# A two-layer graph network on one core: GpSimd scales and adds the sums by source for batches 2 to 7 of the nodes

## The chip, the cores and the metric

The kernel runs on one core of one Trainium2 chip. The metric is the device time of the whole program in microseconds (us). TensorE (PE) does the matrix products, VectorE (DVE), ScalarE (ACT) and GpSimd (POOL) work on tiles in SBUF, and SyncE (SP) issues transfers. GpSimd also issues the indirect transfers (gathers and scatters by index). The engines run side by side, each through its own list of instructions in order, and are tied together by semaphores.

## The reference

x holds 6250 nodes with 256 features; there are 106250 edges (source, destination, weight, type). Two layers follow one another.

```python
# layer 0: weighted mean over the edges, in both directions, half of the features each
msg_fwd = w * x[col, :128];  x_fwd = segment_sum(msg_fwd, row) / clip(deg_row, 1)
msg_bwd = w * x[row, 128:];  x_bwd = segment_sum(msg_bwd, col) / clip(deg_col, 1)
x = layernorm(x + concatenate([x_fwd, x_bwd]))
# layer 1: message per edge, gated relation rows, Clifford-linear maps
m = clifford_linear(h[src] * rel[type], msg_w, msg_b) * gate * norm
x = layernorm(x + clifford_linear(h + segment_sum(m, dst), upd_w, upd_b))
```

## The kernel before

The nodes lie in SBUF in 49 blocks of 128 (a node per partition), the tile `nodes` holding 256 columns for each. The program has four parts. **Forward**: the edges, sorted by destination, are taken in 220 groups of four tiles of 128; each group's weighted source rows are scattered to DRAM in the order of their sources. **Backward**: 220 groups more; GpSimd gathers rows of x, and the sums by destination are added into `acc0`, the sums by source into `src_sum` (which is the front of the tile `acc1`, so the profile calls it `acc`). **Middle stage**: the residual and the first normalisation of all nodes. **Edges of layer 1**: 220 groups again; GpSimd gathers rows of `scaled_nodes`, which the middle stage has stored in DRAM, VectorE multiplies and adds, TensorE sums. A short last part normalises and stores the output.

The change lies in the middle stage. It goes through the nodes in seven batches of seven blocks (`BATCHES = 7`, `BN = 7`; the code counts batches from 0 to 6). For each batch VectorE runs
- `residual0(g)`: two operations for each of seven blocks, one that adds the scaled sum by destination into the upper 128 columns (L1306), and one that adds the scaled sum by source into the lower 128 (L1309);
- `spread0(g)`: a copy of the degrees (L1319), then `mean_and_var` with seven statistics operations (L1293), seven aggregations (L1298) and the addition of epsilon (L1301);
- `coefficients(g)`: five short operations from the reciprocal (L1325) to `row_shift` (L1333).

They stand in the order residual0(0), spread0(0), coefficients(0), residual0(1), spread0(1), and then, for g from 1 to 5, residual0(g+1), coefficients(g), spread0(g+1), with coefficients(6) at the end. ScalarE takes the root of each batch (L840, `node_roots`) and writes the scaled rows in two pieces, four blocks and then three (L849 and L851, `scaled_rows`), into the two tiles `h_rows` (the profile calls them `product`). SyncE stores each piece (L490). A piece's tile is written again only after the store of the batch before has landed (`h_stored`), and ScalarE takes the roots of batch g+1 only after it has written the rows of batch g.

After the last coefficients VectorE fills `src_sum` with zeros (L1352), prepares the first groups of the last edge part (L1367, L1360), and fills the rest of `acc1` with zeros (L1401). GpSimd has nothing to do between its last gather of the backward part (L605) and its first gather of `scaled_nodes` (L624), ahead of which it waits until all pieces are stored:

```python
for h in range(2):
    pool.wait_ge(h_stored[h], 16 * BATCHES)
```

The two waits below are the ones that release the first operation of the middle stage on VectorE, beside those on the input x:

```python
dve.wait_ge(dst_scale_ready, 1)
dve.wait_ge(rdeg_ready, 1)
```

Of the kernel before, what the change touches and what calls it, by code (L numbers as in the profile page):

```python
# [5 lines left out]
ALU = mybir.AluOpType  # L6
# [7 lines left out]
P = 128  # L14
# [10 lines left out]
def build_gnn(nc, x, src, dst, edge_type, edge_weight, rel, msg_w, msg_b, upd_w, upd_b, gate_w, gate_b, out):  # L25
# [13 lines left out]
    N, C = x.shape  # L39
    H = C // 2  # L40
# [8 lines left out]
    G = T // UNROLL  # L49
# [4 lines left out]
    W0 = H + 2  # L54
# [13 lines left out]
    BN = max(d for d in range(1, 2 * UNROLL) if NB % d == 0)  # L68
    BATCHES = NB // BN
# [13 lines left out]
    with ExitStack() as ctx:  # L83
        def sb(name, shape, dt):
            return ctx.enter_context(nc.sbuf_tensor(name, shape, dt))

        def sem(name):
            return ctx.enter_context(nc.semaphore(name))
# [4 lines left out]
        nodes = sb("nodes", [P, NBX * C], F32)  # L93
        acc0 = sb("acc0", [P, NBX * W0], F32)
# [129 lines left out]
        src_sum = acc1[:, 0:NBX * W0]  # L224
        h_rows = product
        deg_dst = sb("deg_dst", [P, NB], F32)
        rdeg_dst = sb("rdeg_dst", [P, NB], F32)
        root_dst = sb("root_dst", [P, NB], F32)
        deg_src = sb("deg_src", [P, NB], F32)
        rdeg_src = sb("rdeg_src", [P, NB], F32)  # L230
# [57 lines left out]
        x_in = sem("x_in")  # L288
        x_tail_in = sem("x_tail_in")
# [64 lines left out]
        run_summed = sem("run_summed")  # L354
        run_added = sem("run_added")
        deg_src_ready = sem("deg_src_ready")
        rdeg_ready = sem("rdeg_ready")
        y_ready = sem("y_ready")
        stats_ready = sem("stats_ready")
# [50 lines left out]
        def tiles(ap, n):  # L410
            return ap.rearrange("p (s c) -> p s c", s=n)

        def columns(engine, table, first, n, most):

            _, values = nc.values_load_multi_w_load_instructions(  # L415
                table[0:1, ds(first, n)], engines=(engine,), min_val=0, max_val=most,
                skip_runtime_bounds_check_because="the tables hold only what most allows")
            return values
# [104 lines left out]
        def _(pool):  # L523
# [76 lines left out]
            def gather_rows(n, q):  # L600
                pool.wait_ge(idx_ready, n)
                pool.wait_ge(x_scaled, n)
                pool.sem_inc(wait_holder, 1)
                for s in range(UNROLL):
                    pool.indirect_dma_start(xg[q][:, s * H:(s + 1) * H], None, x_halves,  # L605
                                            bass.IndirectOffsetOnAxis(ap=gather_idx[q][:, s:s + 1], axis=0)
                                            ).then_inc(x_gathered[q], 16)

            with pool.Fori(0, PAIRS) as i:
                for q in range(2):  # L610
                    gather_rows(i * 2 + (q + 1), q)


            for h in range(2):
# [337 lines left out]
        def _(dve):  # L952
# [37 lines left out]
            for b in range(NB):  # L990
# [11 lines left out]
                if b == CHECK_AT + 2:  # L1002
# [14 lines left out]
                                          op0=ALU.mult, op1=ALU.add))  # L1017
# [4 lines left out]
                                          op0=ALU.mult, op1=ALU.add))  # L1022
            link(dve.tensor_tensor(starts[0:NBX, 6:7], starts[0:NBX, 5:6], starts[0:NBX, 1:2], ALU.add))
            link(dve.tensor_scalar(below_next, iota_t[0:NBX, :], starts[0:NBX, 6:7], None, ALU.is_lt))
            for k in range(3):
                link(dve.tensor_copy(start_bf[0:NBX, k:k + 1], starts[0:NBX, 0:1]))
                if k < 2:
                    link(dve.tensor_tensor(starts[0:NBX, 0:1], starts[0:NBX, 0:1], start_bf[0:NBX, k:k + 1], ALU.subtract))
            dve.scalar_tensor_tensor(out=in_block, in0=iota_t[0:NBX, :], scalar=starts[0:NBX, 5:6], in1=below_next,
                                     op0=ALU.is_ge, op1=ALU.mult).then_inc(table_sel, 1)  # L1030
# [5 lines left out]
            for k in range(2):  # L1036
                sl = slice(k * TH, (k + 1) * TH)
                link(dve.scalar_tensor_tensor(out=off_f[:, sl], in0=iota_t[0:1, sl], scalar=float(P),
                                              in1=bank[5 + 2 * k][0:1, 0:TH], op0=ALU.mult, op1=ALU.add))
# [5 lines left out]
            with dve.If(unsorted > 0):  # L1045
# [10 lines left out]
                with dve.Fori(0, NB) as b:  # L1056
# [4 lines left out]
                                             op0=ALU.is_lt, op1=ALU.mult).then_inc(counted, 1)  # L1061
# [225 lines left out]
            def pairs_of(ap, k):  # L1287

                return ap.rearrange("p (j two) -> p j two", two=2)[:, :, k]

            def mean_and_var(y, q, n, under, stats_sem, var_sem, eps_sem):
                for j in range(BN):
                    bn = dve.bn_stats(stats[:, 6 * j:6 * j + 6], y[:, j * C:(j + 1) * C])  # L1293
                bn.then_inc(stats_sem, 1)
                dve.wait_ge(stats_sem, n)
                dve.sem_inc(wait_holder, 1)
                for j in range(BN):
                    bn = dve.bn_aggr(mean_var[q][:, 2 * j:2 * j + 2], stats[:, 6 * j:6 * j + 6])  # L1298
                bn.then_inc(var_sem, 1)
                dve.wait_ge(var_sem, n)  # L1300
                dve.tensor_scalar(under, pairs_of(mean_var[q], 1), EPS, None, ALU.add).then_inc(eps_sem, 1)  # L1301

            def residual0(g):
                for j in range(BN):
                    b = g * BN + j
                    dve.scalar_tensor_tensor(out=nodes[:, b * C + H:(b + 1) * C], in0=acc0[:, b * W0:b * W0 + H],  # L1306
                                             scalar=rdeg_dst[:, b:b + 1], in1=nodes[:, b * C + H:(b + 1) * C],
                                             op0=ALU.mult, op1=ALU.add)
                    y = dve.scalar_tensor_tensor(out=nodes[:, b * C:b * C + H], in0=src_sum[:, b * W0:b * W0 + H],  # L1309
                                                 scalar=rdeg_src[:, b:b + 1], in1=nodes[:, b * C:b * C + H],  # L1310
                                                 op0=ALU.mult, op1=ALU.add)
                y.then_inc(y_ready, 1)

            def spread0(g):
                q = g % 2
                if g >= 2:
                    dve.wait_ge(h_built, 2 * (g - 1))
                dve.wait_ge(y_ready, g + 1)
                dve.tensor_copy(pairs_of(under_root[q], 0), deg_src[:, g * BN:(g + 1) * BN])  # L1319
                mean_and_var(nodes[:, g * BN * C:(g + 1) * BN * C], q, g + 1, pairs_of(under_root[q], 1), stats_ready, var_ready, eps_added)  # L1320

# [13 lines left out]
            dve.memset(x1_scale[:, NB:NBX], 0.0)  # L1335
            dve.memset(x1_shift[:, NB:NBX], 0.0)
            residual0(0)
            spread0(0)
            coefficients(0)
            residual0(1)  # L1340
            spread0(1)
            for g in range(1, BATCHES - 1):
                residual0(g + 1)
                coefficients(g)
                spread0(g + 1)
            coefficients(BATCHES - 1)
            dve.wait_ge(folded, 3)
            for k in range(2):
                here = upd_t[:, k * C + k * P:k * C + (k + 1) * P]
                dve.tensor_tensor(here, here, ident[:, :], ALU.add).then_inc(upd_plus_ready, 1)  # L1350
            dve.tensor_scalar(acc1_col, tile_base[0:1, :], float(W1) / P, None, ALU.mult).then_inc(tables_ready, 1)
            dve.memset(src_sum, 0.0).then_inc(acc1_zero, 1)  # L1352
            dve.wait_ge(root_dst_ready, 1)
            dve.reciprocal(dst_scale[:, :], root_dst[:, :]).then_inc(dst_scale_ready, 1)
# [117 lines left out]
            for j in range(BN):  # L1472
                y = dve.tensor_scalar(y_out[q][:, j * C:(j + 1) * C], y1[last % 3][:, j * C:(j + 1) * C],
                                      mean_var[q][:, 2 * j:2 * j + 1], rroots[q][:, j:j + 1], ALU.subtract, ALU.mult)
# [347 lines left out]
```

## Time and profile before

| | |
|---|---|
| median of three runs | 3653.79 us (3652.78 to 3658.51) |
| the profiled execution | 3660.8 us, of which the profile's span is 3658.8 us |
| VectorE busy | 2637.3 us, 72% of the span |
| GpSimd busy | 2580.5 us, 71% |
| TensorE busy | 2887.3 us, 79% |
| ScalarE busy | 1468.0 us, 40% |
| middle stage, first L1306 to last L1333 | 2345.2 to 2400.5 us of the span |

Times within the span are counted from its start. A busy share says how much of the whole span an engine worked, not whether it was waited for; the middle stage is 55 us of 3659, and what bounds it must be read from its own rows.

### The profile page before, as it was taken

How to read it: one execution, taken by the hardware profiler on the slowest of the kernel's cores; microseconds unless marked ns; L12 is line 12 of the kernel's file. 1: busy time of each engine (PE TensorE's matmuls, PEld its weight loads, DVE VectorE, ACT ScalarE, POOL GpSimd, SP SyncE). 2: the span in 40 equal slices, each digit the busy share in tenths (PEclk: the TensorE clock that was granted, in tenths of full speed). 3: DMA queues.
4: the chain of work that ended last, by engine and by line, in shares of the span. 5: the costliest groups of instructions: out<-in, count | busy, mean ns of one | idle time of the engine just before them, and what ended most of it. 6: DMA issues, size and time to landing. Idle time of an engine off the chain costs nothing.

```text
span 3658.8 us, 96904 instructions
## 1 busy us (share of the span) xinstructions
PE 2887.3 (79%) x22380; PEld 2324.8 (64%) x22381; DVE 2637.3 (72%) x9272; ACT 1468.0 (40%) x5424; POOL 2580.5 (71%) x2666
## 2 busy tenths in 40 slices
PE   7988899989988677777777777558788877777776
PEld 4888788878877566666666666435555554444445
DVE  7666666666666566666666666788888878787788
ACT  3665566656656444444444444421111111111105
POOL 2777777777777777777777777447777777777770
PEclk8999999999999899999999999879999999999999
DMA  5333333333322344444444444346556556565552
GB/s 140 109 106 106 102 106 106 106 103 106 106 101 100 121 144 143 141 144 141 142 144 142 142 144 140 114 152 181 174 174 181 173 174 178 173 182 174 173 179 72
DMA packets 375748, 506.44 MB, mean 138 GB/s; under 512 B 186608, under 2 KB 234296, under 8 KB 375596
## 3 DMA queue, kind: packets, MB, share of 16 engines
q0 software_dynamic: 98736, 234.36, 22.8%
q1 hardware_dynamic: 207465, 178.27, 16.8%
q10 hardware_dynamic: 69520, 93.50, 7.2%
q8 instruction: 10, 0.16, 0.0%
q14 instruction: 17, 0.14, 0.0%
HBM read 345.52 MB, written 160.33 MB: 138 GB/s over the span
## 4 chain that ended last, share of the span: by engine, by line
issue 24%; DMA 19%; POOL 19%; SPq 17%; DVE 14%; PE 3%; DVEq 2%; ACT 1%; POOLq 0%; ACTq 0%
POOL ring L605 17%; DMA ring<-scaled_nodes,gather_idx 13%; SPq L464 10%; SPq L415 6%; DMA records<-edge_records 5%; DVE product L1379 4%; DVE acc L1393 2%; POOL rows_by_source L590 2%; DVE ring L1367 1%; DVE product L1384 1%; SPq L451 1%; DVE onehot_w L1360 1%; DMA rows_by_source<-ring,scatter_idx 1%; DVEq L415 1%; DVE stats L1293 1%
## 5 line engine op out<-in xcount | busy, mean ns | idle before, releaser
L624 POOL DMA_INDIRECT ring<-scaled_nodes,gather_idx x880 | 858.1, 975 | 370.9 <-issue 361.1
L590 POOL DMA_INDIRECT rows_by_source<-ring,scatter_idx x880 | 870.2, 989 | 296.9 <-issue 184.8
L1575 PE MATMUL bank<-rel_parts,acc 125*128 125x258 bf16 x7920 | 963.3, 274 | 125.4 <-DVE acc L1146 123.7
L605 POOL DMA_INDIRECT ring<-in_x_dram,gather_idx x880 | 839.0, 953 | 285.3 <-issue 285.0
L1575 PEld LDWEIGHTS bank<-rel_parts,acc 125*128 125x128 bf16 x7920 | 757.2, 98 | 272.4 <-DVE acc L1146 165.0
L1750 PE MATMUL bank<-product,onehot_w 128*128 128x257 f32 x1760 | 503.6, 409 | 178.5 <-DVE product L1379 174.1
L1750 PEld LDWEIGHTS bank<-product,onehot_w 128*128 128x128 f32 x1760 | 292.2, 194 | 296.8 <-issue 201.5
L1717 PE MATMUL bank<-rel_parts,ring 125*128 125x257 bf16 x2640 | 379.4, 280 | 91.8 <-DVE ring L1367 91.8
L1230 DVE TENSOR_TENSOR acc<-acc,bank 128x129 f32 x880 | 255.0, 290 | 244.6 <-PE bank L1638 156.9
L876 ACT CAST gather_idx<-records 128x4 int32 (+1 forms) x220 | 43.3, 197 | 957.3 <-DMA ring<-scaled_nodes,gather_idx 957.3
L1393 DVE TENSOR_TENSOR acc<-acc,bank 128x257 f32 x880 | 367.9, 418 | 71.6 <-PE bank L1750 14.0
L1717 PEld LDWEIGHTS bank<-rel_parts,ring 125*128 125x128 bf16 x2640 | 245.7, 100 | 226.5 <-DVE ring L1367 163.1
L797 ACT ACTIVATE ring<-ring,weight 128x128 f32<-128x128 f32 x880 | 281.3, 390 | 254.5 <-DMA ring<-in_x_dram,gather_idx 239.3
L1146 DVE TENSOR_SCALAR acc<-types_early,iota_type 125x256 bf16<-125x256 bf16 (+1 forms) x1760 | 366.8, 295 | 7.3 <-ACT types_early L695 4.2
L702 ACT COPY product<-bank 128x258 f32<-128x258 f32 x660 | 225.4, 376 | 328.1 <-PE bank L1575 311.8
L1379 DVE TENSOR_TENSOR product<-ring 128x257 f32<-128x257 f32 x660 | 243.7, 424 | 140.8 <-DMA ring<-scaled_nodes,gather_idx 128.5
L1647 PE MATMUL bank<-ring,product 128*128 128x129 f32 x2200 | 298.8, 283 | 0.0
L1129 DVE SCALAR_TENSOR_TENSOR ring<-records,valid 128x4 f32<-128x4 f32 x220 | 37.5, 170 | 327.7 <-DMA rows_by_source<-ring,scatter_idx 327.7
L727 ACT ACTIVATE ring<-bank,weight 128x128 f32<-128x128 f32 x880 | 252.0, 371 | 52.8 <-issue 31.7
L1638 PE MATMUL bank<-ring,onehot_w 128*128 128x129 f32 x1760 | 245.1, 282 | 26.0 <-ACT ring L797 25.3
L1647 PEld LDWEIGHTS bank<-ring,product 128*128 128x128 f32 x2200 | 263.2, 191 | 3.6
L1584 PE MATMUL bank<-nodes,onehot_w 128*128 x1760 | 252.7, 287 | 0.0
(223 smaller groups left out, 3982.4 us busy)
## 6 DMA issues: line engine op xcount, KB each, us to landing
ring<-early_relation_rows SPq DMA_DIRECT2D x220, 387.0 KB
ring<-rows_by_source SPq DMA_DIRECT2D x220, 325.0 KB
early_relation_rows<-product ACTq DMA_DIRECT2D x220, 258.0 KB
early_relation_rows<-product ACTq DMA_DIRECT2D x220, 129.0 KB
records<-edge_records SPq DMA_DIRECT2D x880, 2.0 KB
rows_by_source<-ring,scatter_idx POOLq DMA_INDIRECT x880
ring<-in_x_dram,gather_idx POOLq DMA_INDIRECT x880
ring<-scaled_nodes,gather_idx POOLq DMA_INDIRECT x880
```

The lines of the kernel that those rows point to most:

```text
L464: sp.dma_start(records[:, ds(i * (8 * UNROLL) + 4 * (q * UNROLL + s), 4)], rec_dram[ds(offsets[s], P), :]).then_inc(rec_in, 16)
L590: pool.indirect_dma_start(row_dram, bass.IndirectOffsetOnAxis(ap=scatter_idx[m][:, s:s + 1], axis=0), out_rows[m][:, s * W0:(s + 1) * W0], ...
L605: pool.indirect_dma_start(xg[q][:, s * H:(s + 1) * H], None, x_halves, bass.IndirectOffsetOnAxis(ap=gather_idx[q][:, s:s + 1], axis=0)).th ...
L624: pool.indirect_dma_start(hg[q][:, s * W1:(s + 1) * W1], None, h_dram, bass.IndirectOffsetOnAxis(ap=gather_idx[q][:, s:s + 1], axis=0)).th ...
L797: scaled = act.mul(xs[q][:, s * W0:s * W0 + H], xg[q][:, s * H:(s + 1) * H], weight[q][:, s:s + 1])
L1146: eq = dve.tensor_scalar(early_onehot[q][:, k * num * P:(k + 1) * num * P], types_early[0:RT, 0:num * P], iota_type[0:RT, k:k + 1], None, ...
L1379: dve.tensor_tensor(product[q][:, here], hg[q][:, here], rg[q][:, here], ALU.mult).then_inc(tile_product_ready, 1)
L1393: dve.tensor_tensor(here, here, bank[s % SUM_BANKS][:, 0:C + 1], ALU.add).then_inc(acc1_added, 1)
L1575: mm = pe.matmul(banks[t][:, 0:W1], early_onehot[q][:, c0:c0 + P], rel_part[part][:, k * W1:(k + 1) * W1], start=(part == 0 and k == 0), s ...
L1647: mm = pe.matmul(run_bank[q], run_onehot[q][:, j * P:(j + 1) * P], run_rows[q][:, j * W0:j * W0 + H + 1], start=(j == 0), stop=(j == RUN - 1))
L1717: mm = pe.matmul(row_bank[q][t][:, 0:C + 1], type_onehot[q][:, c0:c0 + P], rel_part[part][:, k * W1:k * W1 + C + 1], start=(part == 0 and ...
L1750: pe.matmul(bank[s % SUM_BANKS][:, 0:C + 1], onehot_w[q][:, s * P:(s + 1) * P], product[q][:, s * W1:s * W1 + C + 1], start=True, stop=Tru ...
```

## The change

In batch 0 all stays. For the batches 1 to 6, the seven operations of `residual0` that add the sums by source are taken from VectorE, and GpSimd does the same work for a whole batch in two operations over 7 x 128 columns: it multiplies the sums, in place, with `rdeg_src`, a value per node repeated over 128 columns, and adds the result into the lower halves of `nodes`. A semaphore stands between the two, since the second reads what the first wrote. VectorE waits for `sources_added` ahead of each batch's statistics, and ahead of the filling of `src_sum` with zeros. GpSimd's part stands between its last gather of the backward part and its wait for the stores.

```diff
--- before.py
+++ after.py
@@ -354,6 +354,8 @@
         run_summed = sem("run_summed")
         run_added = sem("run_added")
         deg_src_ready = sem("deg_src_ready")
+        sources_scaled = sem("sources_scaled")
+        sources_added = sem("sources_added")
         rdeg_ready = sem("rdeg_ready")
         y_ready = sem("y_ready")
         stats_ready = sem("stats_ready")
@@ -611,6 +613,19 @@
                     gather_rows(i * 2 + (q + 1), q)
 
 
+            pool.wait_ge(run_added, G + 2)
+            pool.wait_ge(rdeg_ready, 1)
+            pool.wait_ge(x_in, 16)
+            pool.wait_ge(x_tail_in, 16)
+            for g in range(1, BATCHES):
+                sums = src_sum[:, g * BN * W0:(g + 1) * BN * W0].rearrange("p (b w) -> p b w", w=W0)[:, :, 0:H]
+                here = tiles(nodes[:, g * BN * C:(g + 1) * BN * C], BN)[:, :, 0:H]
+                pool.tensor_tensor(sums, sums, rdeg_src[:, g * BN:(g + 1) * BN].unsqueeze(2).broadcast_to([P, BN, H]),
+                                   ALU.mult).then_inc(sources_scaled, 1)
+                pool.wait_ge(sources_scaled, g)
+                pool.tensor_tensor(here, here, sums, ALU.add).then_inc(sources_added, 1)
+
+
             for h in range(2):
                 pool.wait_ge(h_stored[h], 16 * BATCHES)
 
@@ -1303,12 +1318,13 @@
             def residual0(g):
                 for j in range(BN):
                     b = g * BN + j
-                    dve.scalar_tensor_tensor(out=nodes[:, b * C + H:(b + 1) * C], in0=acc0[:, b * W0:b * W0 + H],
-                                             scalar=rdeg_dst[:, b:b + 1], in1=nodes[:, b * C + H:(b + 1) * C],
-                                             op0=ALU.mult, op1=ALU.add)
-                    y = dve.scalar_tensor_tensor(out=nodes[:, b * C:b * C + H], in0=src_sum[:, b * W0:b * W0 + H],
-                                                 scalar=rdeg_src[:, b:b + 1], in1=nodes[:, b * C:b * C + H],
+                    y = dve.scalar_tensor_tensor(out=nodes[:, b * C + H:(b + 1) * C], in0=acc0[:, b * W0:b * W0 + H],
+                                                 scalar=rdeg_dst[:, b:b + 1], in1=nodes[:, b * C + H:(b + 1) * C],
                                                  op0=ALU.mult, op1=ALU.add)
+                    if g == 0:
+                        y = dve.scalar_tensor_tensor(out=nodes[:, b * C:b * C + H], in0=src_sum[:, b * W0:b * W0 + H],
+                                                     scalar=rdeg_src[:, b:b + 1], in1=nodes[:, b * C:b * C + H],
+                                                     op0=ALU.mult, op1=ALU.add)
                 y.then_inc(y_ready, 1)
 
             def spread0(g):
@@ -1316,6 +1332,8 @@
                 if g >= 2:
                     dve.wait_ge(h_built, 2 * (g - 1))
                 dve.wait_ge(y_ready, g + 1)
+                if g:
+                    dve.wait_ge(sources_added, g)
                 dve.tensor_copy(pairs_of(under_root[q], 0), deg_src[:, g * BN:(g + 1) * BN])
                 mean_and_var(nodes[:, g * BN * C:(g + 1) * BN * C], q, g + 1, pairs_of(under_root[q], 1), stats_ready, var_ready, eps_added)
 
@@ -1349,6 +1367,7 @@
                 here = upd_t[:, k * C + k * P:k * C + (k + 1) * P]
                 dve.tensor_tensor(here, here, ident[:, :], ALU.add).then_inc(upd_plus_ready, 1)
             dve.tensor_scalar(acc1_col, tile_base[0:1, :], float(W1) / P, None, ALU.mult).then_inc(tables_ready, 1)
+            dve.wait_ge(sources_added, BATCHES - 1)
             dve.memset(src_sum, 0.0).then_inc(acc1_zero, 1)
             dve.wait_ge(root_dst_ready, 1)
             dve.reciprocal(dst_scale[:, :], root_dst[:, :]).then_inc(dst_scale_ready, 1)
```

In the built program, VectorE's rows around coefficients(0), residual0(1), spread0(1) and residual0(2) stand so before. `nodes`, `acc` and `product` are the tiles told above; `under_root` and `rroots` are small tables with a column or two for each block.

```order
L1333 TENSOR_TENSOR row_shift<-x_shift,rroots 128x7
L1306 SCALAR_TENSOR_TENSOR nodes<-acc,rdeg_dst,nodes 128x128
L1309 SCALAR_TENSOR_TENSOR nodes<-acc,rdeg_src,nodes 128x128
...
L1319 COPY under_root<-deg_src 128x7
L1293 BN_STATS stats<-nodes 128x6 x7
L1298 BN_AGGR mean_var<-stats 128x2 x7
L1301 TENSOR_SCALAR under_root<-mean_var 128x7
```

And so in the changed program, at the same place:

```order
L1351 TENSOR_TENSOR row_shift<-x_shift,rroots 128x7
L1321 SCALAR_TENSOR_TENSOR nodes<-acc,rdeg_dst,nodes 128x128 x7
L1337 COPY under_root<-deg_src 128x7
L1308 BN_STATS stats<-nodes 128x6 x7
L1313 BN_AGGR mean_var<-stats 128x2 x7
L1316 TENSOR_SCALAR under_root<-mean_var 128x7
L1321 SCALAR_TENSOR_TENSOR nodes<-acc,rdeg_dst,nodes 128x128 x7
```

The seven pairs have become seven single operations, and nothing else on VectorE has moved.

GpSimd's rows between its two loops of gathers, in the changed program, with the semaphores that each waits for:

```order
L611 COMPARE_AND_BRANCH
L623 TENSOR_TENSOR acc<-acc,rdeg_src 128x7x128 [waits x_in,x_tail_in,rdeg_ready,run_added]
L626 TENSOR_TENSOR nodes<-nodes,acc 128x7x128 [waits sources_scaled]
L623 TENSOR_TENSOR acc<-acc,rdeg_src 128x7x128
L626 TENSOR_TENSOR nodes<-nodes,acc 128x7x128 [waits sources_scaled]
...
L632 UNCONDITIONAL_BRANCH [waits h_stored1,h_stored0]
```

Before, the wait for the stores followed the first loop directly; now twelve operations stand between them (the pair six times), and nothing holds a pair back but the pair ahead of it.

## Rows read from the trace of the kernel before

**Rows 1.** Chain that ended last, middle stage, summed by line.

```profile
by line: DVE stats L1293 20.8%; DVE nodes L1309 19.9%; DVE nodes L1306 19.9%; ACT product L849 6.4%; DVE mean_var L1298 5.3%; PE bank L1688 5.0%; PE bank L1692 3.1%; issue 3.0%; DVE rroots L1325 2.4%; ACT L826 2.3%; DVE row_scale L1327 2.1%
```

**Rows 2.** Windows of the middle stage: us, busy us (x instructions) of each engine.

```profile
2345.20:2400.50 55.30, 5.09 (x16) 3.46 (x16) 52.34 (x248) 26.75 (x67) 0.00 (x0) 0.56 0.27 95
```

**Rows 3.** Timeline of VectorE, one batch: start us, us, engine, line, operation, count.

```profile
2376.04 0.34 DVE L1306 SCALAR_TENSOR_TENSOR nodes<-acc,rdeg_dst,nodes 128x128 f32<-128x128 f32 x1
2376.30 0.34 DVE L1309 SCALAR_TENSOR_TENSOR nodes<-acc,rdeg_src,nodes 128x128 f32<-128x128 f32 x1
...
2379.71 0.23 DVE L1325 RECIPROCAL rroots<-roots 128x14 f32<-128x14 f32 x1
...
2380.48 2.38 DVE L1293 BATCH_NORM_STATS2 stats<-nodes 128x6 f32<-128x256 f32 x7
...
2383.62 0.17 DVE L1301 TENSOR_SCALAR under_root<-mean_var 128x7 f32<-128x7 f32 x1
2383.70 0.34 DVE L1306 SCALAR_TENSOR_TENSOR nodes<-acc,rdeg_dst,nodes 128x128 f32<-128x128 f32 x1
```

**Rows 4.** Timeline of ScalarE, batches 1, 5 and 6; the idle time and its releaser in brackets.

```profile
2365.20 2.08 ACT L849 ACTIVATE product<-nodes,row_shift,row_scale 128x256 f32<-128x256 f32 x4 [4.15 <-DVE row_shift L1333]
...
2395.86 2.07 ACT L849 ACTIVATE product<-nodes,row_shift,row_scale 128x256 f32<-128x256 f32 x4 [3.82 <-DVE row_shift L1333]
...
2399.50 0.21 ACT L840 ACTIVATE roots<-under_root 128x14 f32<-128x14 f32 x1
2401.83 2.08 ACT L849 ACTIVATE product<-nodes,row_shift,row_scale 128x256 f32<-128x256 f32 x4 [2.12 <-DMA scaled_nodes<-product]
```

**Rows 5.** Timeline around the end of the stage, VectorE and GpSimd.

```profile
2399.74 0.24 DVE L1325 RECIPROCAL rroots<-roots 128x14 f32<-128x14 f32 x1 [0.61 <-ACT roots L840]
2400.38 0.16 DVE L1333 TENSOR_TENSOR row_shift<-x_shift,rroots 128x7 f32<-128x7 f32 x1
2402.76 5.47 DVE L1352 MEMSET acc<- 128x6500 f32 x1 [1.30 <-issue]
2410.24 0.95 POOL L624 DMA_INDIRECT ring<-scaled_nodes,gather_idx  x1 [72.61 <-issue]
2418.45 1.10 DVE L1379 TENSOR_TENSOR product<-ring 128x257 f32<-128x257 f32 x3 [0.94 <-DVE acc L1401]
```

**Rows 6.** Timeline around the start of the stage, VectorE and GpSimd.

```profile
2336.68 0.95 POOL L605 DMA_INDIRECT ring<-in_x_dram,gather_idx  x1 [0.30 <-issue]
2344.67 0.41 DVE L1281 RECIPROCAL rdeg_src<-deg_src 128x49 f32<-128x49 f32 x1
2345.24 0.35 DVE L1306 SCALAR_TENSOR_TENSOR nodes<-acc,rdeg_dst,nodes 128x128 f32<-128x128 f32 x1
```

**Rows 7.** Source lines of GpSimd's elementwise operations: duration ns min/median/max.

```profile
L577 POOL TENSOR_TENSOR product<-product,rel_parts x2: 2137/2138/2139, 40.8 to 44.1; 125x1032 f32<-125x1032 f32 x2
L552 POOL TENSOR_TENSOR product<-product,ring x4: 988/1019/1202, 17.3 to 20.2; 125x256 f32<-125x256 f32 x4
```

**Rows 8.** Timeline, early part: VectorE beside GpSimd's L552.

```profile
14.72 4.83 DVE L988 TENSOR_SCALAR acc<-acc 125x850 bf16<-125x850 bf16 x10
17.32 4.11 POOL L552 TENSOR_TENSOR product<-product,ring 125x256 f32<-125x256 f32 x4 [12.57 <-DMA gate_bb<-in_L_gnn_gate_b_dram]
18.52 1.03 DVE L988 TENSOR_SCALAR acc<-acc 125x850 bf16<-125x850 bf16 x1
21.93 4.17 DVE L988 TENSOR_SCALAR acc<-acc 125x850 bf16<-125x850 bf16 x14
```

**Rows 9.** Timeline, early part: VectorE beside GpSimd's L577.

```profile
40.01 1.24 DVE L1038 SCALAR_TENSOR_TENSOR acc<-acc,bank 1x440 f32<-1x440 f32 x2 [1.14 <-PE bank L1508]
40.80 2.14 POOL L577 TENSOR_TENSOR product<-product,rel_parts 125x1032 f32<-125x1032 f32 x1 [3.85 <-ACT rel_parts L660]
41.28 2.13 DVE L1040 TENSOR_SCALAR acc<-acc 1x880 int32<-1x880 f32 x1
45.87 0.83 DVE L1077 TENSOR_SCALAR acc<-tile_base 1x880 int32<-1x880 f32 x1 [2.46 <-issue]
```

## The prediction

> **What bounds the kernel now.** I read the chain that ended last first, cut to the middle stage, since only what lies on it is worth anything. There the two residual lines of VectorE hold 19.9% each of 55 us, and the statistics 20.8% [rows 1]; the windows say the same in another way: VectorE is busy 52.34 of 55.30 us, ScalarE 26.75, GpSimd not at all [rows 2]. So VectorE bounds this stage, almost without a gap, and GpSimd is free: its last gather of the backward part starts at 2336.68 and the next at 2410.24, with 72.61 us of idle time before it [rows 5, 6].
>
> Then VectorE's own timeline, for the price of each piece. One batch runs from 2376.04 to 2383.70, so a batch takes 7.66 us. Its 14 residual operations take the time from 2376.04 to 2379.71, 3.67 us, or 0.262 us each (the duration of 0.34 us overlaps with the next) [rows 3]. ScalarE's timeline shows the neighbour that comes next: in most batches it waits 3.8 us for VectorE's `row_shift`, but between batch 5 and 6, where VectorE had no residual left to do, it waited 2.12 us for the landing of a store instead, and its two starts lie 5.97 us apart (2395.86 to 2401.83) [rows 4]. This is the least distance of two batches that ScalarE and the stores allow.
>
> **What is removed.** VectorE loses 7 operations in each of 6 batches: 42 x 0.262 = 11.0 us. A batch falls from 7.66 to 7.66 - 1.83 = 5.83 us, just under the 5.97 of ScalarE and the stores. So that loop becomes the bound, if nothing else does. Batch 1's rows started at 2365.20 [rows 4]; two residuals ahead of it (those of batches 1 and 2) become shorter, 2 x 1.83 = 3.67, so it starts at 2361.53. Five distances of 5.97 later, batch 6 starts at 2391.38 where it was 2401.83: 10.45 us gained. The last store, and with it GpSimd's first gather, moves by as much. VectorE's end depends on the root of batch 6, which ScalarE takes 3.64 us after the start of batch 5's rows, with `row_shift` 0.88 us behind it (2395.86, 2399.50, 2400.38) [rows 4, 5]; that start is now 2361.53 + 4 x 5.97 = 2385.41, so `row_shift` comes at 2389.93, again 10.45 us earlier. Both ways out of the stage, the two fillings with zeros on VectorE up to 2418.45 and the gathers from 2410.24, follow it [rows 5]. The last edge part then starts from the same state, only earlier. The gain, before any cost: 10.4 us.
>
> **What is added.** Twelve operations of 7 x 128 = 896 elements on GpSimd. The trace has the operation in another size: 1032 elements in 2138 ns, 2.07 ns an element [rows 7]; for 896 that is 1.86 us. The shorter one, 256 elements in 1019 ns, gives 3.98 ns an element [rows 7], but VectorE ran beside it and part of this is waiting (below), so I take the first. One batch is then 3.7 us and all six 22.3 us. GpSimd's first starts with `rdeg_src`, at 2345.08 (2344.67 + 0.41), 0.16 us ahead of VectorE's first residual [rows 6]. Left alone it ends at 2367.4. VectorE wants batch 1 not before 2345.2 + 7.66 for batch 0 and 1.83 for its own residuals, 2354.7 against GpSimd's 2348.8, and the others 5.8 us apart, so the new waits (`sources_added`, in front of the statistics and of the filling with zeros) would all be found open. The semaphore between the two operations of a pair costs nothing that VectorE sees. Its cover is 5.9 us for batch 1 and grows.
>
> **The disputed cost: do the two engines hold each other up?** The trace has three places where GpSimd's elementwise operation ran beside VectorE. Beside the four of L552 (17.32 to 21.43), ten of VectorE's L988 took 4.83 us, where fourteen took 4.17 just behind them; one of them took 1.03 us, as long as one of GpSimd's, and the four GpSimd operations followed one another without a gap [rows 8]. It reads as turns: one of mine, one of yours. Beside L577 (40.80 to 42.94), VectorE's L1040 took 2.13 us, from 41.28 to 43.41, ending half a microsecond after GpSimd; the same operation took 0.83 us at 45.87 [rows 9]. So an instruction of VectorE whose operands all lie in SBUF was held until the end of GpSimd's. Against it, L1038, two operations of 0.6 us up to 41.25, with one input in PSUM, neither was held nor held GpSimd, whose 2138 ns are those of its twin [rows 7, 9]. The residual operation reads both its tensors from SBUF and isn't in these rows. Its hold is bounded by nothing (as L1038) and by the whole 1.86 us of each operation (as L1040). All its tensors are in SBUF, and it is that in which L1040 and L988 differ from L1038; so I take it to be nearer to L1040.
>
> Then the worst place is the first batch. VectorE has 14 residual operations in a row from 2345.24, and GpSimd's twelve start in the same moment, with nothing to space them. In turns, each of the twelve holds one of VectorE's: 12 x 1.86 = 22.3 us, in which VectorE does 12 operations instead of 85. If two slip through wherever GpSimd waits for its own semaphore, VectorE does three per pair, and its 14 are through after 9.3 operations: 17.4 us. The 2.7 that are left then run beside the statistics, where short copies (L1319, L1301) may be held once or twice. I take 21. The sum is 21.0 - 10.4 = 10.6 us slower, with 7.0 and 11.9 as the ends. ScalarE, which waits for coefficients(0), starts later by the same, and all behind it shifts.
>
> The Trainium skill, page "SBUF — State Buffer", section "Who interferes with whom", states it outright: a DVE instruction with two SBUF inputs contends with a GpSimd instruction that reads SBUF, and whoever comes second waits until the first has finished. By the page the sum is the one above, 10.6 us slower; by L1038 alone, the only operation of this kind in the rows, it would be 10.4 us faster. The trace agrees with the page in the cases of L988 and L1040, and has no row for two SBUF inputs.
>
> **The rivals.** (a) *No hold between these two kinds of operation.* For it, L1038 [rows 9]. Then all twelve are hidden and the 10.4 us stand: 3653.8 - 10.4 = 3643.4. This is the one on the other side. It decides through the number of operations that are held: below 10.4 / 1.86 = 5.6 of the twelve, the change is faster. Chance 0.26. (b) *GpSimd is the one that waits.* VectorE's residuals follow one another so closely that GpSimd gets in only between them. A batch of 5.83 us has 1.83 of residuals and 4.0 of the rest, and GpSimd needs 3.7: it keeps up, with two to four single holds at the seams, 4 to 7 us. Against it, the turns of rows 8. About 3648. Chance 0.09. (c) *No hold, but GpSimd is slow*, at 3.98 ns an element [rows 7]: 3.57 us an operation, the last at 2345.1 + 42.8 = 2387.9, and VectorE wants it when batch 5's coefficients are done, 2361.5 + 4 x 5.83 = 2384.8. It waits 3.1 us, and the gain falls to some 7: 3646.8. Chance 0.05. (d) *Hold and slow together*: L552 less the 0.3 us of the VectorE operation that it waits for is 0.72 us, 2.8 ns an element, 2.5 us an operation, twelve 30 us: 20 us slower, 3673. Chance 0.05.
>
> **How the numbers follow.** The sum is made against the profiled execution, 3660.8 us (span 3658.8 and 2.0 around it): 3671.4. That execution lies 7.0 us above the median of the runs, so against the median, 3653.8, it is 3664.4. The forecast has a chance of 0.55, and its own range, with the runs' scatter of some 3 us, is 3658 to 3670. Rival (a) lies 21 us away on the other side, so a range of 8 in 10 has to reach it: 3641 to 3672. A measurement of this kernel can tell about 0.2% from no change, 7.3 us. The forecast gives slower beyond that in most of its cases, and not where the hold is at its lower end of 17.4: 0.45 of its 0.55. With (d) this makes 0.50 slower. Faster by more than 0.2%: 0.22 of (a) and 0.08 of (b) and (c) together, 0.30. The rest, 0.20, is the same.
>
> **What would show it.** In the changed profile, the residuals of batch 0 (L1321 and L1325 there) start 1.9 to 2.1 us apart instead of 0.26, in step with GpSimd's L623 and L626; the first `row_shift` comes 17 to 22 us later than before; from there on a batch takes 5.8 to 6.0 us on VectorE, ScalarE is released by `scaled_nodes` landing rather than by `row_shift`, and the stage ends near 2411. GpSimd's operations show 1.9 us each, or a little more where they wait their turn. If the fourteen residuals of batch 0 still take 3.7 us, the hold isn't there and (a) is right: the stage then ends at 2390. The prediction is wrong too if GpSimd's operation takes far other than 1.9 us, or if its first starts so late that batch 0 is already through.

## The result and the profile after

| | before | changed |
|---|---|---|
| median | 3655.19 us (3652.78 to 3658.83, 8 runs) | 3666.5 us (3661.42 to 3669.46, 8 runs) |
| ratio to before | | 1.0029, 95% interval 1.0018 to 1.0040 |
| profiled span | 3658.8 us | 3662.3 us |
| middle stage, first residual to last `row_shift` | 2345.24 to 2400.38, 55.1 us [rows 5, 6] | 2340.42 to 2405.09, 64.7 us |
| VectorE's residual operations in it | 98 | 56 |

The changed kernel is 11.3 us slower by the medians and 10.6 by the ratio, with 4 us either way, though VectorE has 42 operations less. The forecast was 10.6 us slower, 3664.4 us.

The first thing to read is VectorE's timeline of the changed kernel around batch 0 (start us, us, engine, line, operation):

```profile
2340.42 1.81 DVE L1321 SCALAR_TENSOR_TENSOR nodes<-acc,rdeg_dst,nodes 128x128 f32<-128x128 f32 x1
2342.15 2.06 DVE L1325 SCALAR_TENSOR_TENSOR nodes<-acc,rdeg_src,nodes 128x128 f32<-128x128 f32 x1
2344.14 1.77 DVE L1321 SCALAR_TENSOR_TENSOR nodes<-acc,rdeg_dst,nodes 128x128 f32<-128x128 f32 x1
...
2360.57 2.10 DVE L1325 SCALAR_TENSOR_TENSOR nodes<-acc,rdeg_src,nodes 128x128 f32<-128x128 f32 x1
2362.59 0.34 DVE L1321 SCALAR_TENSOR_TENSOR nodes<-acc,rdeg_dst,nodes 128x128 f32<-128x128 f32 x1
2362.85 0.34 DVE L1325 SCALAR_TENSOR_TENSOR nodes<-acc,rdeg_src,nodes 128x128 f32<-128x128 f32 x1
2363.23 0.17 DVE L1337 COPY under_root<-deg_src 128x7 f32<-128x7 f32 x1
...
2367.61 0.16 DVE L1351 TENSOR_TENSOR row_shift<-x_shift,rroots 128x7 f32<-128x7 f32 x1
```

and beside it GpSimd's, in the same stretch:

```profile
2340.40 1.68 POOL L623 TENSOR_TENSOR acc<-acc,rdeg_src 128x896 f32<-128x896 f32 x1 [7.56 <-issue]
2342.16 1.91 POOL L626 TENSOR_TENSOR nodes<-nodes,acc 128x896 f32<-128x896 f32 x1
2344.02 1.74 POOL L623 TENSOR_TENSOR acc<-acc,rdeg_src 128x896 f32<-128x896 f32 x1
...
2360.58 1.94 POOL L626 TENSOR_TENSOR nodes<-nodes,acc 128x896 f32<-128x896 f32 x1
```

The same operation that took 0.34 us before [rows 3] takes 1.8 or 2.1 us, in step with GpSimd's, twelve times; the thirteenth starts behind GpSimd's last and takes 0.34 us again. From 2340.42 to 2362.59 VectorE does twelve operations in 22.17 us, which is 19.0 us more than 12 x 0.262. Below, such an operation is called held, and one exchange of the two engines a turn. Nothing in these rows is marked as waiting: the hold stands inside the duration, so VectorE looks busy. The windows row of the stage shows how this deceives (us; busy us of PE, PEld, DVE, ACT, POOL):

```profile
2340.40:2405.20 64.80, 3.45 (x16) 2.55 (x16) 60.42 (x206) 26.85 (x67) 21.65 (x12) 0.56 0.23 81
```

VectorE is busy 60.42 of 64.80 us with 206 operations, where it was 52.34 with 248 [rows 2].

After batch 0 the stage runs nearly as the cheaper work would have it. ScalarE's timeline, batches 3 to 6:

```profile
2387.63 2.07 ACT L864 ACTIVATE product<-nodes,row_shift,row_scale 128x256 f32<-128x256 f32 x4 [1.86 <-DMA scaled_nodes<-product]
...
2393.53 2.08 ACT L864 ACTIVATE product<-nodes,row_shift,row_scale 128x256 f32<-128x256 f32 x4 [2.05 <-DMA scaled_nodes<-product]
...
2400.58 2.07 ACT L864 ACTIVATE product<-nodes,row_shift,row_scale 128x256 f32<-128x256 f32 x4 [3.20 <-DMA scaled_nodes<-product]
...
2406.67 2.08 ACT L864 ACTIVATE product<-nodes,row_shift,row_scale 128x256 f32<-128x256 f32 x4 [2.24 <-DMA scaled_nodes<-product]
```

What releases it is now the landing of a store and not `row_shift` [rows 4], at distances of 5.90, 7.05 and 6.09 us where batches took 7.66.

One caution for reading such profiles: the stage starts 4.8 us earlier in this execution than in that of before (2340.42 against 2345.24 [rows 6]), with the same code ahead of it, and over all executions below its start varies between 2338.6 and 2344.9. So the stage's length is what compares, and the two spans alone would have shown only 3.5 us.

### The profile page after: what moved, and what is told of

Its sections match the earlier page's. It is cut to its first block and busy times, and to the rows that moved or that the text cites. A ratio compares the mean times of both kernels' runs of the same rounds, so it can differ in the third digit from the quotient of the medians.

```text
span 3662.3 us, 96877 instructions
## 1 busy us (share of the span) xinstructions
PE 2870.1 (78%) x22380; PEld 2319.2 (63%) x22381; DVE 2644.9 (72%) x9230; ACT 1466.0 (40%) x5424; POOL 2609.4 (71%) x2678
```

## The experiments

The theory: an operation of VectorE that reads two tensors from SBUF can't run beside an elementwise operation of GpSimd that reads SBUF. They take turns, one for one, and each turn costs VectorE the time from one of GpSimd's operations to the next (1.85 us here) less its own (0.26). The rivals were costs of the new waits and the stores, a conflict over the tiles that both engines touch, and a hold of VectorE by any GpSimd work, or of any VectorE work. The stage is always taken from the start of the first residual to the start of the last `row_shift` in the one profiled execution of each kernel (before 55.1 us, changed 64.7). Each ratio is to the runs of the kernel before that belong to it, with medians of 3655.19 us for the changed kernel, 3655.39 for e1 to e4 and 3655.82 for e5 to e8; it can differ from the ratio of two medians in the fourth place. What stands indented under each edit was expected before it ran.

| run | stage, from and to | us | median us | ratio to before | 95% interval |
|---|---|---|---|---|---|
| changed | 2340.42 to 2405.09 | 64.7 | 3666.50 | 1.0029 | 1.0018 to 1.0040 |
| e1 no GpSimd work | 2340.39 to 2385.51 | 45.1 | 3644.72 | 0.9973 | 0.9963 to 0.9982 |
| e2 unrelated tile | 2344.94 to 2422.55 | 77.6 | 3676.43 | 1.0052 | 1.0036 to 1.0069 |
| e3 GpSimd writes only | 2343.17 to 2398.37 | 55.2 | 3658.34 | 1.0007 | 0.9997 to 1.0017 |
| e4 one SBUF input | 2338.58 to 2396.43 | 57.9 | 3659.60 | 1.0011 | 1.0002 to 1.0021 |
| e5 late start | 2343.16 to 2403.46 | 60.3 | 3662.60 | 1.0019 | 1.0009 to 1.0028 |
| e6 half operations | 2343.68 to 2403.20 | 59.5 | 3662.32 | 1.0018 | 1.0008 to 1.0027 |
| e7 in the statistics | 2342.16 to 2389.64 | 47.5 | 3648.72 | 0.9980 | 0.9970 to 0.9990 |
| e8 six of seven | 2344.58 to 2391.15 | 46.6 | 3650.18 | 0.9986 | 0.9977 to 0.9995 |

**e1, the gain without the hold.**

```diff
-                ...
-                pool.tensor_tensor(sums, sums, rdeg_src[...]..., ALU.mult).then_inc(sources_scaled, 1)
-                pool.wait_ge(sources_scaled, g)
-                pool.tensor_tensor(here, here, sums, ALU.add).then_inc(sources_added, 1)
+                pool.sem_inc(sources_added, 1)
```

> The changed kernel without GpSimd's twelve operations: for batches 1 to 6 the sums by source are left out of the output, and the semaphore is counted up at once. Theory (VectorE is held by GpSimd's operations, in turns): with nothing to hold it, the fourteen residuals of batch 0 take 3.7 us again, the stage from the first residual to the last row_shift is 45 us (before 55.1, changed 64.7), and the whole is 10 us faster than before, ratio 0.9973. Rival (the stage is longer because the new waits or the stores cost something, not GpSimd): the stage stays above 55 us and the ratio at or above 1.000.

```profile
2340.39 0.35 DVE L1316 SCALAR_TENSOR_TENSOR nodes<-acc,rdeg_dst,nodes 128x128 f32<-128x128 f32 x1
...
2343.81 0.35 DVE L1320 SCALAR_TENSOR_TENSOR nodes<-acc,rdeg_src,nodes 128x128 f32<-128x128 f32 x1
```

The fourteen residuals of batch 0 start 0.26 us apart again, the stage takes 45.1 us, and the whole is 10.7 us faster than before. The wait instructions on VectorE and the stores, which are all still there, don't make the kernel slower: what does is GpSimd's twelve operations, 64.7 - 45.1 = 19.6 us of stage. Of these 19.0 are the held residuals; the rest is at the stores, since ScalarE's batches 1 to 6 start over 30.8 us in the changed kernel's execution and over 30.1 in this one.

**e2, other data.** VectorE's work is that of before; GpSimd works on a tile that is idle in this stage. Not shown in the edit: GpSimd starts as in the changed kernel, and VectorE waits for the twelfth operation ahead of its filling with zeros.

```diff
+            for n in range(1, 13):
+                if n > 1:
+                    pool.wait_ge(sources_added, n - 1)
+                pool.tensor_tensor(ring[:, 1024:1920], ring[:, 0:896], ring[:, 128:1024], ALU.mult).then_inc(sources_added, 1)
```

> The kernel before, with VectorE's work as it was, and beside it twelve GpSimd operations of 896 elements that multiply a part of a tile that nobody else uses in this stage, one after the other with a wait between them; only extra work, nothing left out. Theory (the hold is between the engines, whatever the data): each of the twelve holds one residual, 12 x 1.6 = 19 us, ratio 1.0052, and the first residuals start 1.8 to 2.1 us apart. Rival (VectorE waits because GpSimd works on the same tiles, acc and nodes): no residual is held, ratio 1.000, the first fourteen take 3.7 us.

VectorE's timeline, first and twelfth and thirteenth residual, and GpSimd's:

```profile
2344.94 2.21 DVE L1314 SCALAR_TENSOR_TENSOR nodes<-acc,rdeg_dst,nodes 128x128 f32<-128x128 f32 x1
...
2368.55 2.22 DVE L1317 SCALAR_TENSOR_TENSOR nodes<-acc,rdeg_src,nodes 128x128 f32<-128x128 f32 x1
2370.70 0.34 DVE L1314 SCALAR_TENSOR_TENSOR nodes<-acc,rdeg_dst,nodes 128x128 f32<-128x128 f32 x1
...
2344.93 25.70 POOL L620 TENSOR_TENSOR ring<-ring 128x896 f32<-128x896 f32 x12 [7.66 <-DVE rdeg_src L1289]
```

Twelve are held again, 2.15 us apart, and the stage is 22.5 us longer than before. So the hold needs no tile that both engines touch. It is a little dearer than the 19 us expected, since one of GpSimd's operations here follows the other every 25.70 / 12 = 2.14 us. The ratio came out at the 1.0052 that was expected; with four runs its interval is wide.

**e3, GpSimd only writes.** As e2, with this operation in place of the multiplication:

```diff
+                pool.memset(ring[:, 0:2048], 0.0).then_inc(sources_added, 1)
```

> As the run with the unrelated tile, but the twelve GpSimd operations are fillings with zeros of 2048 elements, 1.7 to 1.8 us each: they write and read nothing. Theory in the form of the page (two SBUF inputs against an operation that reads SBUF): no residual is held, the first fourteen take 3.7 us, ratio 1.000. Rival (any GpSimd operation on SBUF holds VectorE's residuals): about as with the unrelated tile, 19 us, ratio 1.005.

```profile
2343.17 0.35 DVE L1314 SCALAR_TENSOR_TENSOR nodes<-acc,rdeg_dst,nodes 128x128 f32<-128x128 f32 x1
2343.44 0.35 DVE L1317 SCALAR_TENSOR_TENSOR nodes<-acc,rdeg_src,nodes 128x128 f32<-128x128 f32 x1
...
2346.97 1.72 DVE L1327 COPY under_root<-deg_src 128x7 f32<-128x7 f32 x1
2347.05 2.37 DVE L1301 BATCH_NORM_STATS2 stats<-nodes 128x6 f32<-128x256 f32 x7
...
2351.47 0.94 DVE L1340 COPY x_scale<-rroots 128x7 f32<-128x7 f32 x1
2351.55 0.86 DVE L1341 TENSOR_TENSOR row_shift<-x_shift,rroots 128x7 f32<-128x7 f32 x1
2351.62 0.78 DVE L1314 SCALAR_TENSOR_TENSOR nodes<-acc,rdeg_dst,nodes 128x128 f32<-128x128 f32 x1
2351.89 0.52 DVE L1317 SCALAR_TENSOR_TENSOR nodes<-acc,rdeg_src,nodes 128x128 f32<-128x128 f32 x1
...
2343.13 22.28 POOL L620 MEMSET ring<- 128x2048 f32 x12 [7.60 <-DVE rdeg_src L1289]
```

GpSimd works as long as in the changed kernel, 22.28 us, and the fourteen residuals of batch 0 run at their old pace; the stage is 55.2 us long. Copies are another matter. The one at 2351.47 ended late, at 2352.41, and so did the three operations behind it, though they started at their usual distances; nothing of it shows in the stage's length. The interval of the ratio includes 1; the median is 3 us above that of before, which these runs can't tell from nothing.

**e4, one input from PSUM.** Only in batch 0.

```diff
-                    y = dve.scalar_tensor_tensor(..., in0=acc0[:, b * W0:b * W0 + H],
+                    y = dve.scalar_tensor_tensor(..., in0=acc0[:, b * W0:b * W0 + H] if g else iota_bank,
...
-                        y = dve.scalar_tensor_tensor(..., in0=src_sum[:, b * W0:b * W0 + H],
+                        y = dve.scalar_tensor_tensor(..., in0=iota_bank,
```

> The changed kernel, but in batch 0 all fourteen residuals take their first input from a bank of PSUM instead of the sums in SBUF, so that batch 0 gets a wrong residual. Theory (only an operation with two SBUF inputs is held, as L1038 in the trace of before): batch 0 takes some 4 to 5 us and isn't held; but GpSimd then still has nine or ten operations to do when VectorE comes to coefficients(0), whose products read two SBUF inputs, and to the seven residuals of batch 1: about eight holds of 1.6 us remain, 13 us, so the ratio is about 1.0006 to 1.0015 and at least 4 us are won against the changed kernel. Rival (every operation of VectorE is held): batch 0 takes 22 us as in the changed kernel, ratio 1.003.

```profile
2338.58 0.35 DVE L1321 SCALAR_TENSOR_TENSOR nodes<-bank,rdeg_dst,nodes 128x128 f32<-128x128 f32 x1
...
2341.95 0.34 DVE L1325 SCALAR_TENSOR_TENSOR nodes<-bank,rdeg_src,nodes 128x128 f32<-128x128 f32 x1
2342.32 1.57 DVE L1337 COPY under_root<-deg_src 128x7 f32<-128x7 f32 x1
2343.80 2.37 DVE L1308 BATCH_NORM_STATS2 stats<-nodes 128x6 f32<-128x256 f32 x7
...
2347.61 1.89 POOL L626 TENSOR_TENSOR nodes<-nodes,acc 128x896 f32<-128x896 f32 x1
...
2347.93 0.24 DVE L1343 RECIPROCAL rroots<-roots 128x14 f32<-128x14 f32 x1 [0.36 <-ACT roots L855]
2348.20 1.32 DVE L1345 TENSOR_TENSOR row_scale<-rroots 128x7 f32<-128x7 f32 x1
...
2351.17 9.94 DVE L1321 SCALAR_TENSOR_TENSOR nodes<-acc,rdeg_dst,nodes 128x128 f32<-128x128 f32 x7
```

The same operation, beside the same GpSimd work, isn't held when one input lies in PSUM. The seven of batch 1, with both in SBUF, take 9.94 us instead of 1.92; five of GpSimd's operations start in that time, 1.6 us for each. In all the stage is 57.9 - 45.1 = 12.8 us longer than without GpSimd's work, where 13 were expected. Small operations are held too: a copy of 128 x 7 elements took 1.57 us and a product of 128 x 7, with two inputs in SBUF, 1.32. The statistics at their 2.37 us and the reciprocal at its 0.24 are not held. So size doesn't decide, and the number of inputs in SBUF doesn't decide alone: the copy, the statistics and the reciprocal have one each. The theory above holds for the residuals and the products; for operations with one input these runs show which were held and not why.

**e5, a later start.** `pool.wait_ge(y_ready, 1)` ahead of GpSimd's first operation.

> The changed kernel, but GpSimd's first operation waits until VectorE has done batch 0's residuals; after that its twelve run one behind the other as before. Theory (turns between GpSimd's operations and those of VectorE with two SBUF inputs or a copy): batch 0's residuals take 3.7 us, its statistics run free, and then a product and a copy of coefficients(0) and all seven residuals of batch 1 are held, some 14 us in all against 19 in the changed kernel: ratio about 1.0012, 5 to 7 us better than the changed kernel, and still not faster than before. Rival (only the simultaneous start is to blame, and GpSimd later finds enough room beside VectorE): the gain of 10 us comes back, ratio 0.9975.

```profile
2354.46 12.81 DVE L1322 SCALAR_TENSOR_TENSOR nodes<-acc,rdeg_dst,nodes 128x128 f32<-128x128 f32 x7
2367.30 1.87 DVE L1338 COPY under_root<-deg_src 128x7 f32<-128x7 f32 x1
```

Batch 0 is free, and the hold moves to batch 1, where all seven residuals are held (12.81 us), and to small copies. The stage is 4.4 us shorter than in the changed kernel, a little less than the 5 to 7 expected, and still 5.2 longer than before. The simultaneous start isn't the fault, only the place where it showed. The ratio is somewhat above the one expected, with that inside its interval; a second copy (L1338, 1.87 us) was held that I hadn't counted.

**e6, operations of half the size.** Each of GpSimd's two operations becomes two, one for each half of the columns, of 448 elements; the semaphore stands between the two multiplications and the two additions as before.

> The changed kernel with each GpSimd operation cut in two of 448 elements. Theory (turns: one operation of VectorE for one of GpSimd's): each of the fourteen residuals of batch 0 now waits for a half, so they start 0.9 to 1.0 us apart instead of 1.85, batch 0 takes some 13 us instead of 22.7, and the ten halves that are left hold a few operations of the coefficients and of batch 1: about 14 us in all, ratio 1.0012. Rival (the hold is a share of the bandwidth, a loss in proportion to GpSimd's elements wherever they meet): the residuals are slowed as much as before for as long as GpSimd works, so GpSimd's 22 us still cost 19, ratio 1.003.

The fourteen residuals of batch 0 start 0.94 to 1.14 us apart (the first two, and the last, of VectorE's timeline):

```profile
2343.68 1.06 DVE L1327 SCALAR_TENSOR_TENSOR nodes<-acc,rdeg_dst,nodes 128x128 f32<-128x128 f32 x1
2344.67 1.02 DVE L1331 SCALAR_TENSOR_TENSOR nodes<-acc,rdeg_src,nodes 128x128 f32<-128x128 f32 x1
...
2356.87 1.02 DVE L1331 SCALAR_TENSOR_TENSOR nodes<-acc,rdeg_src,nodes 128x128 f32<-128x128 f32 x1
```

All fourteen are held, each for half as long, and the stage is 5.2 us shorter than in the changed kernel though GpSimd does the same work: 14.4 us over e1's, where 14 were expected. The ratio's interval has the expected 1.0012 in it and not the rival's 1.003. So it is turns and not a share of bandwidth.

**e7 and e8, GpSimd's work beside the statistics.**

```diff
+                if g <= 2:
+                    pool.wait_ge(y_ready, g)
+                else:
+                    pool.wait_ge(coef_ready, g - 1)
                 pool.tensor_tensor(sums, sums, ...
```

In e8 GpSimd's two operations moreover end after the sixth block of each batch, and VectorE's condition for the seventh is `if g == 0 or j >= BY_POOL`, with `BY_POOL = 6`.

e7:

> The changed kernel, but each pair of GpSimd waits for the point in VectorE's program behind which the statistics of the batch ahead stand (y_ready for the first two pairs, coef_ready for the other four). Theory: the statistics (one SBUF input, 3.0 us) aren't held, the pair (3.7 us) outlasts them by 0.7 us a batch, which holds the addition of epsilon and the next residual: a batch of 6.5 us, the stage 48 to 49 us against 55.1 before and 64.7 changed, ratio 0.998. Rival (the statistics are held too): each batch grows by 3 us and the gain is gone, ratio at or above 1.000.

e8:

> As the one before, but GpSimd takes six blocks of seven in each batch and VectorE keeps the seventh, so that a pair (3.1 us) ends with the statistics. Theory: next to no hold, 36 residuals leave VectorE, 9.4 us, with 0 to 0.3 us of hold a batch: ratio 0.9976. Rival (pairs outlast the statistics by more than their excess length, since they start late): no better than the one before.

One batch of e7, VectorE and GpSimd:

```profile
2366.08 2.38 DVE L1312 BATCH_NORM_STATS2 stats<-nodes 128x6 f32<-128x256 f32 x7
2368.61 0.57 DVE L1317 BATCH_NORM_AGGREGATE mean_var<-stats 128x2 f32<-128x6 f32 x7 [0.15 <-DVE stats L1312]
2369.22 0.69 DVE L1320 TENSOR_SCALAR under_root<-mean_var 128x7 f32<-128x7 f32 x1
2369.83 1.91 DVE L1325 SCALAR_TENSOR_TENSOR nodes<-acc,rdeg_dst,nodes 128x128 f32<-128x128 f32 x7
...
2366.17 1.68 POOL L627 TENSOR_TENSOR acc<-acc,rdeg_src 128x896 f32<-128x896 f32 x1 [2.64 <-DVE row_shift L1355]
2367.93 1.95 POOL L630 TENSOR_TENSOR nodes<-nodes,acc 128x896 f32<-128x896 f32 x1
```

The statistics and aggregations, with one input each, run at full pace under GpSimd's pair; only the addition of epsilon is held, here for 0.5 us, since the pair outlasts them. The six pairs hold it for 0.1 to 0.5 us each, and the stage takes 47.5 us, 2.4 over e1's. The kernel is 7.1 us faster than before by the medians, 0.9980, the best median of those that compute everything. e8 shortens the stage by another 0.9 us, to 46.6; that is e1's 45.1 and 1.6 for the six residuals that VectorE keeps, so next to no hold is left, as expected. But its ratio was expected at 0.9976 and is 0.9986, with the expected one just outside its interval, and the intervals of e7 and e8 overlap: which of the two is faster stays open.

## Why the prediction was right, step by step

**What bounds the stage and what is removed.** The gain without any cost was put at 10.4 us; e1 measured 10.0 on the stage (55.1 - 45.1) and 10.7 on the whole. That ScalarE and the stores would become the bound, with 5.97 us a batch, is seen in the releasers above. The five distances were 5.7 to 7.1 us, 30.8 together (from 2375.86 to 2406.67) where five of 5.97 are 29.85; the 1.0 us more is the one of 7.05, between batches 4 and 5. That distance is the longest in e1 (6.54), e4 (6.91) and e8 (6.70) too, leaving aside the first; why its store lands later isn't shown. So in the changed kernel's execution the gain was 9.5 us (19.0 of hold less the 9.5 by which the stage grew), and the forecast had 10.4.

**GpSimd's price.** 1.86 us an operation was read off 1032 elements [rows 7]. Measured: 1.73 us for the multiplication and 1.92 for the addition, 22.1 us for the twelve with all between them; 22.3 was forecast. The forecast had one price for both and lies between the two, so it met the sum more closely than either operation.

**The disputed hold.** This was the step that decided, and the trace of before had no row for it, only neighbours on both sides [rows 8, 9]. One of them was read too widely: of the ten L988 that took 4.83 us together, only the last three ran beside GpSimd, whose first L552 started at 17.32:

```profile
17.27 2.28 DVE L988 TENSOR_SCALAR acc<-acc 125x850 bf16<-125x850 bf16 x3
```

They took 2.28 us where three of the fourteen behind them take 0.9 (4.17 / 14 each), so the reading of turns stands, on three operations and not on ten. The hold fell as chosen: the residual with two SBUF inputs is held (the changed kernel, e2), the one with an input in PSUM isn't (e4). The reason given, that all tensors of a held operation lie in SBUF, is too wide: those of the statistics do as well, and they ran free (e7). The number of turns was left between "one for one" and "three for a pair"; it was one for one, twelve of twelve, also across GpSimd's semaphore. The term was mis-sized by 2 us: 21.0 was taken, 19.0 measured. The upper end of 22.3 charged each turn with GpSimd's whole operation and forgot that VectorE's own 0.26 us is no loss; a turn costs 1.85 - 0.26 = 1.59. With it the sum would have been 19.0 - 10.4 = 8.6, against 9.5 on the stage; the 0.9 between them is the long distance above.

That 10.6 lies so near the 11.3 of the medians is in part luck. The hold was taken 2 us too dear and the gain 1 us too large, which partly cancel, and the medians can't tell 10.6 from 8.6: their interval is 4 us either way. The sign, the place and the order of size are what the forecast had right.

**The rivals.** (a), no hold, is what e3 and e4 make by taking away one of its two conditions each, and e1 gives its time, 3644.7 for 3643.4. (b), that GpSimd waits, is ruled out: in the changed kernel its operations follow one another within 0.1 us. (c) and (d) needed 2.5 to 3.6 us an operation, and 1.7 to 1.9 were measured. The point from which (a) decides, 5.6 held operations, becomes 10.0 / 1.59 = 6.3 with the measured terms. No run stands near it: e4's holds of 12.8 us are worth eight turns, and it is slower than before; e7's of 2.4 are worth one and a half, and it is faster.

**Signs named ahead.** Residuals in step with GpSimd: yes, 1.7 to 2.0 us apart where 1.9 to 2.1 was named. First `row_shift` 17 to 22 us later: it comes 27.2 us after the first residual, and before it came 8.3 after it (2353.54 - 2345.24), so 18.9 later.

```profile
2353.54 0.15 DVE L1333 TENSOR_TENSOR row_shift<-x_shift,rroots 128x7 f32<-128x7 f32 x1
```

ScalarE released by stores: yes, from batch 2 on, with distances of 5.7 to 6.1 us but for the one of 7.05. The stage's end "near 2411" wasn't met (2405.1), since in this execution the stage began 4.8 us earlier.

The Trainium skill, page "SBUF — State Buffer", section "Who interferes with whom", has both halves of the rule: contention for a DVE instruction with two SBUF inputs, and only with a GpSimd instruction that reads SBUF. Here e2 and e3 bear out the second half (22.5 us of hold against none), and e4 the first. The copies and the addition of epsilon that were held in e4, e5 and e7 have one input and lie outside these two halves.

## What to carry to other kernels

Before giving elementwise work to an idle GpSimd, look at what VectorE does at that moment. Here each GpSimd operation that reads SBUF could cost one operation of VectorE with two SBUF inputs, or a copy, GpSimd's whole length, so a few long GpSimd operations beside many short VectorE ones are dear. Count the meetings, not the elements, and start GpSimd's work where VectorE reads PSUM or runs the batch statistics: the same twelve operations were worth +11 us or -7 us, by where they stood. Don't take one SBUF input as a promise: small copies were held. In the profile the hold hides inside VectorE's durations; compare the mean duration of one form before and after, not the busy share.

## What the runs showed of the hardware

All this is for tiles of 128 partitions in f32, and for GpSimd operations with two inputs or none; one with a single input wasn't tried.

- An operation of VectorE of 128 x 128 elements with two SBUF inputs and one of GpSimd of 128 x 896 alternate one for one (twelve of twelve, a residual every 1.85 us), also where GpSimd waits for its own semaphore in between.
- Some small VectorE operations with one SBUF input are held too: copies and additions of a constant (128 x 7 elements: 1.57 us in e4, 0.69 in e7, where 0.17 is usual). The batch statistics (2.37 us), the aggregations (0.57) and the reciprocal (0.24) aren't.
- Beside GpSimd's fillings with zeros (e3), a copy on VectorE took 1.72 us by its own row, and the statistics behind it started 0.08 us after it. This copy, the one at 2351.47 and an addition of epsilon ended at 2348.69, 2352.41 and 2359.85, each within 0.04 us of the end of the filling beside it, and operations behind them ended late too: the ends waited and the starts didn't. Why, is open.
- GpSimd's product took 1.68 to 1.74 us with one operand repeated along the row, and 2.07 with two full ones (e2); its addition in place, with two full ones, took 1.89 to 1.94. Whether it is the operand or the place of the tiles wasn't tried.
